# Dilated attention with a LoRA layer: gathering the block maxima of four partition quadrants by transfers in place of VectorE reductions

### What is the reference?

```python
x = x + layernorm(attention(layernorm(x)))     # x: 8 x 512 x 128, f32
x = x + layernorm(h @ W.T + b + h @ (up_aux @ lora_up @ lora_down @ down_aux).T)   # h = layernorm(x)

def attention(h):                              # 16 heads of 64
    q, k, v = (h @ w).reshape(B, S, 16, 64)    # for w_q, w_k, w_v
    scores = einsum('bqhd,bkhd->bhqk', q, k) / 8 + mask
    return einsum('bhqk,bkhd->bqhd', softmax(scores), v).reshape(B, S, 1024) @ w_o
# mask: 0 for keys of the own segment of 64, or at a distance that is a
# multiple of 4 and at most 256; minus infinity elsewhere
```

### What was edited?

The four reductions that only copied a quadrant each are taken out. In their place the queue of SyncE, which issues the kernel's other transfers as well, waits for the block maxima and issues four transfers from SBUF to SBUF, 32 partitions x 48 f32 each. VectorE waits for all four (64 counts) at the head of `shifts`, behind `add_even`, and for the earlier ones before it writes the block maxima again.

```diff
@@ SyncE, in step(i, s)
                 p = Pos(i, s, LAG_S)
                 if p.valid(TOTAL):
 
+                    wait_step(sp, blk_max_ready, p, 1, 1)
+                    sp.sem_inc(sp_passed, 1)
+                    wait_step(sp, neg_max_ready, p, 2, 0)
+                    for kq in range(4):
+                        sp.dma_start(quad_max[:, kq, :], blk_max[32 * kq:32 * kq + 32, :]).then_inc(quad_placed, 16)
+
                     wait_step(sp, shift_ready, p, 1, 1)
@@ VectorE
-                wait_step(dve, quad_max_ready, p, 4, 0)
+                wait_step(dve, quad_placed, p, 64, 0)
                 dve.tensor_reduce(blk_max[:], turned[:].rearrange("q (b k) -> q b k", k=32), AX_X, ALU.max).then_inc(blk_max_ready, 1)
 
-            def maxima(p):
-
-
-                wait_step(dve, blk_max_ready, p, 1, 1)
-                wait_step(dve, neg_max_ready, p, 2, 0)
-                for kq in range(4):
-                    dve.tensor_reduce(quad_max[:, kq, :], blk_max[32 * kq:32 * kq + 32, :].unsqueeze(2), AX_X, ALU.max).then_inc(quad_max_ready, 1)
-
             def shifts(p):
 
-                wait_step(dve, quad_max_ready, p, 4, 4)
+                wait_step(dve, quad_placed, p, 64, 64)
                 wait_step(dve, neg_maxT_ready, p, 1, 0)
@@ VectorE, in step(i, s)
                     turn(ps)
-                    maxima(ps)
                 if pv.valid(TOTAL):
                     add_even(pv)
```

More of the change, by code:

```diff
@@ L237, in dilated_attention_lora_block @@
         blk_max_ready = sem("blk_max_ready")
-        quad_max_ready = sem("quad_max_ready")
+        quad_placed = sem("quad_placed")
         neg_max_ready = sem("neg_max_ready")
```

### Where does the old version spend its time?

One profiled execution on the slowest core, in us unless ns is written; L12 is line 12 of the kernel. 1 busy time (PEld: TensorE's weight loads), 2 busy tenths in 40 slices (PEclk: granted clock), 3 DMA queues, 4 the chain that ended last, 5 costly groups with the idle time before them and its releaser, 6 DMA issues.

```text
span 706.0 us, 22215 instructions
## 1 busy us (share of the span) xinstructions
PE 620.6 (88%) x8677; PEld 452.8 (64%) x8677; DVE 569.7 (81%) x1531; ACT 477.5 (68%) x740; POOL 499.3 (71%) x297
## 2 busy tenths in 40 slices
PE   2775999998999989898999999898999899998731
PEld 1742667776777767676777767576677677776531
DVE  1556797799989998799989998799889998899343
ACT  2044778886878777687788777587788787886420
POOL 2033568787788778687888878687788778877352
PEclk9777999999999999999999999999999999999785
DMA  5000000000001100100001100100001000000010
GB/s 157 1 0 16 3 17 3 17 17 17 3 3 32 33 3 2 35 18 17 2 3 32 32 3 3 35 17 17 2 4 46 17 2 3 17 18 2 1 32 15
DMA packets 14214, 12.30 MB, mean 17 GB/s; under 512 B 2223, under 2 KB 11668, under 8 KB 14100
## 3 DMA queue, kind: packets, MB, share of 16 engines
q1 hardware_dynamic: 13632, 10.62, 5.1%
q10 hardware_dynamic: 468, 0.15, 0.1%
HBM read 6.44 MB, written 2.10 MB: 12 GB/s over the span
## 4 chain that ended last, share of the span: by engine, by line
PE 58%; DVE 22%; issue 8%; ACT 8%; DMA 2%; POOL 2%; ACTq 0%; DVEq 0%; POOLq 0%
PE work L529 13%; PE score L460 8%; PE work L504 8%; PE score L467 6%; PE work L520 4%; DVE blk_max L807 4%; DVE turned L802 4%; PE work L454 4%; PE score L477 4%; PE work L455 3%; PE work L456 3%; ACT p_hi L704 2%; DVE quad_max L815 2%; DVE att L794 2%; PE work L578 2%
## 5 line engine op out<-in xcount | busy, mean ns | idle before, releaser
L403 POOL TENSOR_TENSOR p_lo<-p,p_hi 128x1536 f16<-128x1536 f32 x64 | 198.8, 3106 | 0.9 <-ACT p_hi L704 0.9
L396 POOL TENSOR_TENSOR y_lo<-y_sb,y_hi 128x1024 f16<-128x1024 f32 x64 | 136.7, 2135 | 67.8 <-ACT y_hi L699 67.7
L695 ACT ACTIVATE y_sb<-work 128x512 f32<-128x512 f32 x128 | 76.4, 597 | 96.8 <-PE work L456 95.3
L802 DVE STREAM_TRANSPOSE turned<-score 128x1536 f32<-128x1536 f32 x64 | 113.3, 1771 | 33.9 <-PE score L467 33.8
L529 PE MATMUL work<-vo,z_sb 128*128 128x128 f32 x1024 | 131.3, 281 | 3.6 <-ACT z_sb L710 3.5
L529 PEld LDWEIGHTS work<-vo,z_sb 128*128 128x128 f32 x1024 | 119.1, 191 | 10.8 <-ACT z_sb L710 6.2
L807 DVE TENSOR_REDUCE blk_max<-turned 128x48 f32<-128x1536 f32 x64 | 112.2, 1753 | 2.5
L409 POOL TENSOR_TENSOR att_odd<-att_odd,u_sb 128x512 f32<-128x512 f32 x56 | 77.6, 1386 | 35.8 <-ACT u_sb L725 35.4
L725 ACT ACTIVATE u_sb<-work,rden 128x128 f32<-128x128 f32 x224 | 63.8, 368 | 54.0 <-DVE rden L790 54.0
L715 ACT ACTIVATE p<-score,g_max 128x1536 f32<-128x1536 f32 x64 | 98.6, 1541 | 2.3 <-PE score L467 2.3
L704 ACT ACTIVATE p_hi<-p 128x1536 f16<-128x1536 f32 x64 | 94.0, 1468 | 0.0
(11 more groups left out here) (138 smaller groups left out, 1112.9 us busy)
## 6 DMA issues: line engine op xcount, KB each, us to landing
x_in<-_attn_hidden_states_dram SPq DMA_DIRECT2D x8, 256.0 KB, 3.0
xn<-xn SPq DMA_DIRECT2D x32, 64.0 KB, 2.5
x_res<-_attn_hidden_states_dram SPq DMA_DIRECT2D x8, 256.0 KB, 2.8
out_dram<-x_out SPq DMA_DIRECT2D x8, 256.0 KB, 2.1
y_lo<-shift SPq DMA_DIRECT2D x64, 2.0 KB
wq_sb<-in_L_attn_w_q_dram SPq DMA_DIRECT2D x1, 512.0 KB, 4.6
wk_sb<-in_L_attn_w_k_dram SPq DMA_DIRECT2D x1, 512.0 KB, 6.1
wv_sb<-in_L_attn_w_v_dram SPq DMA_DIRECT2D x1, 512.0 KB, 7.4
```

Source lines behind the costliest of these rows:

```text
L396: pool.tensor_tensor(y_lo[p.s % 4][:].rearrange("d h p r x -> d (h p r x)"), y_sb[p.s % 2][:].rearrange("d h n -> d (h n)"), y_hi[p.s % 4] ...
L403: pool.tensor_tensor(p_lo[p.s % 4][:], p32[p.s % 2][:], p_hi[p.s % 4][:], ALU.subtract).then_inc(p_ready, 1)
L695: act.activation(y_sb[py.s % 2][:, h, :], work[h][:], ACT.Copy).then_inc(y_copied, 1)
L802: dve.transpose(turned[:], score[p.s % 2][:]).then_inc(turned_ready, 1)
```

### How long did it take before?

| | |
|---|---|
| median of 3 runs | 708.58 us (707.5 to 708.76) |
| profiled execution: time, span | 707.74 us, 706.0 us |
| TensorE (PE) busy | 620.6 us, 88% |
| VectorE (DVE) busy | 569.7 us, 81% |
| ScalarE (ACT) busy | 477.5 us, 68% |
| GpSimd (POOL) busy | 499.3 us, 71% |
| chain that ended last | PE 58%, DVE 22%, ACT 8% |
| `quad_max` reductions, VectorE | 256 of 192 ns, 49.1 us busy |

### What did the forecast say?

The prediction took VectorE's program order to bound 42 of 64 steps, TensorE's scores the other 22. From 708.6 us, plus 71 for the bound steps, minus 8 for shrinking waits, it came to about 772 us, range 742 to 806.

### Did it help?

Run time went up by 9.2%.

The kernel takes 774.28 us (770.56 to 775.21) where the kernel before, in runs beside it, took 708.37 us: ratio 1.0924, 95% interval 1.0897 to 1.095. It is slower by 65.9 us. The forecast was 772 us, within 742 to 806.

What follows compares the result with a forecast made beforehand.

Steps and rivals of the forecast that it cites:

- The interval: On VectorE, from the end of the block maxima to the first reduction reading all four quadrants: 2.14 us, becoming 3.8.
- The bound steps: The 42 of 64 steps where VectorE itself was late: each grows by about 1.7 us, 71 us in all.
- The other steps: The 22 steps where VectorE waited for scores, 33.8 us together: that waiting takes most of their growth.
- the mean wait of 1.5 us for scores: VectorE's wait ahead of the next score transpose in 22 steps: it takes most of the growth there.
- the 8 us put on waits elsewhere that would shrink: Some waits for TensorE elsewhere than ahead of the score transpose shrink, put at 8 us off the time.
- the 0.86 us of reductions: Four reductions a step taken off VectorE, 0.86 us; not the interval that counts, which the even-head sum mostly fills.
- The forecast's case for the other side: Issues overlap, all quadrants land within 2.14 us; bound steps shed some 0.4 us, about 692 us; chance of faster 0.05.

### Why was the prediction right, and where it only came out even?

**The main cause.** The loss is VectorE standing still, in its fixed order of work, until the fourth of four serially issued transfers has landed. With one of the four transfers (the other quadrants left constant) the kernel took 703.56 us, with two 724.71, with all four 774.28; with all four issued beside the old reductions, and their data not needed, 711.53, where the kernel before took 707.98. The transfers' presence therefore costs some 3.6 us, and waiting for all of them in series some 60. In the trace of the changed kernel the landing is what VectorE waited for last in 58 of 64 steps, 117.2 us in all, and TensorE then waited 51.5 us for the transfer of the shift that follows, against 4.3 before. TensorE's mean granted clock was also lower, 0.937 of full speed against 0.949. TensorE makes up 13% of the chain that ended last, some 100 us, so by these rows we estimate that as worth no more than 1 to 2 us.

**The interval was read rightly.** The forecast put the time from the end of the block maxima to the first reduction over the quadrants at 3.8 us in place of 2.14, from three issues of 0.65 us and a landing of 1.75 us after the last issue began. Measured were 0.62 and 1.78 us, and a median interval of 3.85 us. The Trainium skill, "DMA: Bandwidth & Descriptors", section on the anatomy of one DMA, puts a fixed cost of about 2.0 us on a transfer issued from GpSimd and says that it is mostly completion, not setup. These transfers were issued from SyncE, and the trace is near that: 1.78 us for 6 KB, and some 1.2 us of that, two thirds, come after the issue's own 0.57 us.

**The bound steps.** The forecast said that the 42 steps in which VectorE had not waited for scores would each grow by 1.7 us, 71 us in all. In those 42 steps the interval grew from 99.5 to 172.9 us, that is by 73.4. It holds.

**The other steps, and what is given back.** Here the forecast missed twice, and the misses cancel; that it came out within 3 us of the time is luck to that extent. It let the mean wait of 1.5 us for scores take most of the growth of the other 22 steps. But 11 of these 22 waits were shorter than 0.45 us, and a step can't give back more than it waited: with each wait counted up to 1.7 us, they add up to 21.1 us. In those 22 steps the interval grew by 47.3 us (46.0 to 93.3), while the wait for scores fell by 21.0 us only, from 33.8 to 12.8. So 26 us were left that the forecast put at nearly nothing. Part of the growth are late steps: 13 of all 64 had intervals of 4.5 to 6.4 us, 19 us above the median together; in 11 of them a transfer landed late, and in the other two VectorE waited 3.2 us for TensorE's output matmuls.

The second miss is the 8 us put on waits elsewhere that would shrink. Over all steps the interval grew by 120.7 us (145.5 to 266.2), and the span of the traced execution by 67.5 (706.0 to 773.5). So 53 us came back outside the interval, 21.0 of them in the waits for scores and 32 elsewhere. The waits ahead of `ffn` (the LoRA layer's sum, 12.7 to 5.4 us) and of `xT_lo` (the low part of x, 14.8 to 10.0) gave 12.1 us. VectorE's own work outside the interval took 21.8 us less (444.9 to 423.1), which the forecast didn't have at all; 20.0 of that are the four groups of operations that apply the layer norms, 58.4 us busy before and 38.4 after. Against it stand 3.6 us more of idle time ahead of two transposes; the rest, some 2 us, are small waits.

**What VectorE was relieved of was worth little.** The forecast held that the 0.86 us of reductions were not the interval that counts, as the even-head sum fills most of it. That holds. With neither reductions nor transfers the kernel took 697.71 us, 1.6% less than before, though 49.1 us of VectorE's work were gone: it then waited 62.7 us in 57 steps for TensorE's output matmuls ahead of the even-head sum, against 20.6 in 11. The forecast's case for the other side, some 692 us if everything landed within the old interval, hoped for 17 us. That is too much: with nothing to wait for the gain was 10.3, and with one transfer 4.4.

### What carries over to other kernels?

Before work is moved from an engine to transfers, measure the interval in that engine's program order from the producer to the first reader, and what independent work stands in it; set against that the handover, all issues ahead of the last one in its queue, and one landing. Here one transfer just fitted into 2.2 us and four in series did not: each further issue took 0.62 us, and each of the four landed a median of 1.7 to 1.8 us after its own issue began. So we read the number of issues as what decided, not the bytes; no run moved the same bytes in fewer issues or from more queues. And look at the single waits before you let a mean wait take up a delay: here 11 of 22 were shorter than 0.45 us, where the delay was 1.7. The Trainium skill, "DMA: Bandwidth & Descriptors", rules for kernel authors, advises to issue early and wait late; this kernel's 117.2 us of waits in 58 steps are what it costs where the order of work leaves too little between the two.

### What did the runs show of the hardware?

VectorE's tensor-with-scalars operations, which apply the layer norms, got shorter though nothing in them changed. One group before, and the same one after (count: duration ns min/median/max, first and last start us):

```profile
L774 DVE TENSOR_SCALAR hid<-x_mid,t_mv,t_rstd x32: 327/329/3189, 184.0 to 693.1; 128x128 f32<-128x128 f32 x32
```

```profile
L780 DVE TENSOR_SCALAR hid<-x_mid,t_mv,t_rstd x32: 327/328/346, 198.7 to 760.6; 128x128 f32<-128x128 f32 x32
```

The longest of 32 fell from 3189 to 346 ns. Before, 21 of the 128 operations of the four such groups took 1.28 to 3.19 us, and each of these ran beside a GpSimd operation; the other 107 took at most 0.4 us and ran beside none. The one of 3189 ns started just after GpSimd's `p_lo`, which takes 3106 ns, and ended 0.08 us after it; seven more of this group took 1.36 to 1.39 us beside the sum for the odd heads. After, only 3 of the 128 met a GpSimd operation. The Trainium skill, "SBUF — State Buffer", section on who interferes with whom, says that VectorE and GpSimd share a port pair, and that in VectorE's two-port modes the later one is blocked for the other's whole instruction. The 3189 ns agree with that; no run here isolates it.

The time from the start of an issue to the landing isn't constant. Over the 256 transfers of the changed kernel:

```profile
L326 SPq DMA_DIRECT2D quad_max<-blk_max x256: 522/584/1683, 53.8 to 724.2; - x128
...
DMA to landing us min/median/max: 1.7/1.8/3.8
```

The late landings come with packets of the two queues that the profile labels `instruction`. Of these 256 transfers, 178 had no such packet under way between the start of the issue and the landing, and all of them landed after 1.70 to 1.79 us. The other 78 had one, and among them are all 32 that took over 2.0 us. With the four transfers beside the old reductions, with two transfers a step and with one, 39, 13 and 4 took over 2.0 us (up to 3.3, 3.6 and 3.6), every one beside such a packet. The changed kernel's DMA queues in two stretches, packets first: from 552 to 559 us, with a fourth transfer that landed after 3.75 us,

```profile
q1 hardware_dynamic: 192, 0.02, 2.2%
q8 instruction: 1, 0.02, 1.1%
```

and from 291 to 295 us, with four that took at most 1.78:

```profile
q1 hardware_dynamic: 192, 0.02, 3.7%
```

So the two coincide without an exception on the late side. That these packets are the cause is not isolated: no run took them away, and 46 of the 78 transfers beside one landed within 2.0 us.
